# Selective scan and mixture of experts on 8 cores: one layout for dt, step 0 over history and own tokens, later states added onto drives in PSUM, the norm in PSUM, early logits

## The diff under test

dt is computed for all 256 tokens in one layout, channels by tokens, one half of the channels at a time (L + 1 columns with a zero whose log is subtracted). dt and dt*u of the history are then transposed on TensorE where the history sums need them. Step 0 (states 0 and 1) leaves the history sum: VectorE scans history and own tokens together, one scan of 512 columns for each half of the channels, with the decay at the first own token cut by the flag. For steps 1 to 7 VectorE writes the drives into PSUM, TensorE adds the state to the first column of the drives there with one-column matmuls, and the scan reads the drives from PSUM; the copies of the state go. Products are written over X, and TensorE adds them to Y as transposes. The inputs of the norm lie in PSUM, and its reciprocal root is taken by ScalarE (Ln, Exp) instead of GpSimd (pow). Up chunks 0 and 1 are split by GpSimd instead of VectorE; chunks 0 to 3 have a buffer of their own; ScalarE splits gate and up chunk 3 and down chunk 1 later. The logits come ahead of the low half of the first gate chunk. The load of dt_w is issued by ScalarE's queue instead of as the fifth on SyncE's. The counts of the filler matmuls (keep_awake) change.

```diff
-FILL_START, FILL_CHANNELS, FILL_PROJ, FILL_DT, FILL_STEP, FILL_NORM = 6, 2, 1, 2, 1, 11
...
+FILL_START, FILL_CONV, FILL_U, FILL_SOFTPLUS, FILL_DT, FILL_STEP, FILL_NORM = 6, 8, 0, 4, 2, 1, 10
...
+        def drives(s):
+            return ps[:, (s + 1) % 2, :]
...
+            act.dma_start(dtw[:, :], dt_w).then_inc(dtw_in, 16)
...
-            split_low(0)
-            split_low(1)
-
-            pool.wait_ge(x_var, 1)
-            nc.gpsimd.tensor_tensor(rs2[:, :], mv2[:, 1:2], minus_half[:, 0:1], ALU.pow).then_inc(x_rstd, 1)
+            split_low(0, 0, low_gate)
+            split_low(0, 1, low_up_early)
+            split_low(1, 0, low_gate)
+            split_low(1, 1, low_up_early)
...
+            leave(1)
+            leave_both(2)
             diagonals(5)
+            leave_both(3)
+            diagonals(6)
+            leave_both(4)
+            diagonals(7)
...
+            absolute(0)
+            negative_exp(0)
+            absolute(1)
+            log_one_plus(0)
+            negative_exp(1)
+            log_one_plus(1)
...
+            def full_decay(h):
+
+                act.wait_ge(A_ready, 1)
+                act.wait_ge(dt_ready, h + 1)
+                for k in range(PAIR):
+                    ins = nc.scalar.activation(dA0[:, h, k, 1:], dt[:, h, 1:], ACT.Exp,
+                                               scale=Aneg[:, h * NS + k:h * NS + k + 1])
+                ins.then_inc(dA0_ready, 1)
...
-            for c in range(4):
-                split_high(c)
-            for c in range(2):
-                split_high_down(c)
+            split_high(0)
+            act.wait_ge(tg_ready, 1)
+            act.wait_ge(szT_psum, 1)
+            nc.scalar.activation(szT[:, :], pszT, ACT.Identity, scale=tg[:, 0:1]).then_inc(szT_ready, 1)
+            split_high(1)
+            split_high_down(0)
+            split_high(2)
+
+            act.wait_ge(eps_set, 1)
+            act.wait_ge(x_mean, 1)
+            nc.scalar.activation(lv2[:, :], mv2[:, 1:2], ACT.Ln, bias=eps[:, 0:1]).then_inc(x_log, 1)
+            act.wait_ge(x_log, 1)
+            nc.scalar.activation(rs2[:, :], lv2[:, :], ACT.Exp, scale=-0.5).then_inc(x_rstd, 1)
 
...
             silu(0)
-            split_high_down(2)
+            split_high_down(1)
             silu(1)
+            split_high(3)
             for c in range(CHUNKS):
                 keep_hidden(c)
                 if c + 2 < CHUNKS:
                     silu(c + 2)
                 if c + 4 < CHUNKS:
                     split_high(c + 4)
-                if c + 3 < CHUNKS:
-                    split_high_down(c + 3)
+                if c + 2 < CHUNKS:
+                    split_high_down(c + 2)
...
+            def less(h):
+
+                dve.wait_ge(positive_done, h + 1)
+                nc.vector.scalar_tensor_tensor(pv(h), wv[:, h, :], -1.0, rest[:, h, :], ALU.add,
                                                ALU.subtract).then_inc(rest_done, 1)
...
+            def full_drive(h):
+
+                dve.wait_ge(du_ready, h + 1)
+                dve.wait_ge(b0_ready, 1)
+                dve.wait_ge(drives_open, 1)
+                nc.vector.tensor_tensor(
+                    ps[:, h, :].rearrange("p (k t) -> p k t", k=PAIR),
+                    du[:, h, :].unsqueeze(1).to_broadcast([P, PAIR, L]), brow0, ALU.mult).then_inc(driven0, 1)
+
+            def full_scan(h):
+
+                dve.wait_ge(dA0_ready, h + 1)
+                dve.wait_ge(dA_zero, 1)
+                nc.vector.tensor_scalar(dA0[:, h, :, T:T + 1], dA0[:, h, :, T:T + 1], c1("flag"), None,
+                                        ALU.mult).then_inc(dA0_cut, 1)
+                dve.wait_ge(dA0_cut, h + 1)
+                dve.wait_ge(driven0, h + 1)
+                nc.vector.tensor_tensor_scan(X0[:, h, :, :].rearrange("p k t -> p (k t)"),
+                                             dA0[:, h, :, :].rearrange("p k t -> p (k t)"), ps[:, h, :], 0.0,
+                                             ALU.mult, ALU.add).then_inc(scanned0, 1)
...
+            def drive(s):
+
+                dve.wait_ge(b_ready, s // 2 + 1)
+                dve.wait_ge(scanned0, (1, 2)[s != 1])
+                if s > 2:
+                    dve.wait_ge(scanned, s - 2)
+                row = PAIR * (s % 2)
+                nc.vector.tensor_tensor(
+                    drives(s).rearrange("p (k h t) -> p k h t", k=PAIR, h=H),
+                    du[:, :, T:].unsqueeze(1).to_broadcast([P, PAIR, H, T]),
+                    brows(s // 2)[:, row:row + PAIR, :].unsqueeze(2).to_broadcast([P, PAIR, H, T]),
+                    ALU.mult).then_inc(driven, 1)
...
             def scan(s):
-                if s == 0:
-                    dve.wait_ge(dA_zero, 1)
-                dve.wait_ge(dA_ready, PAIR * (s + 1))
-                dve.wait_ge(S_kept, s + 1)
-                if s == 0:
-                    dve.wait_ge(driven_first, 1)
-                else:
-                    dve.wait_ge(driven, s // 2 + 1)
-                n = slice(PAIR * s, PAIR * (s + 1))
-                flat = X[:, n, :, :].rearrange("p k h t -> p (k h t)")
-                nc.vector.tensor_tensor_scan(flat, dA[:, n, :, :].rearrange("p k h t -> p (k h t)"), flat, 0.0,
+                if s == 1:
+                    dve.wait_ge(dA_zero, 2)
+                dve.wait_ge(dA_ready, PAIR * s)
+                dve.wait_ge(S_ready, s)
+                n = slice(PAIR * (s - 1), PAIR * s)
+                nc.vector.tensor_tensor_scan(X[:, n, :, :].rearrange("p k h t -> p (k h t)"),
+                                             dA[:, n, :, :].rearrange("p k h t -> p (k h t)"), drives(s), 0.0,
                                              ALU.mult, ALU.add).then_inc(scanned, 1)
...
+                nc.vector.tensor_tensor(X[:, at:at + n, :, :], X[:, at:at + n, :, :],
+                                        crows[:, row:row + n, :].unsqueeze(2).to_broadcast([P, n, H, T]),
...
+            full_drive(0)
+            full_scan(0)
+            full_drive(1)
+            full_scan(1)
+            drive(1)
+            dve.wait_ge(c_ready, 1)
+            dve.wait_ge(scanned0, H)
+            nc.vector.tensor_tensor(X0[:, :, :, T:], X0[:, :, :, T:],
+                                    crows[:, 0:PAIR, :].unsqueeze(1).to_broadcast([P, H, PAIR, T]),
+                                    ALU.mult).then_inc(prod_done, 1)
+            drive(2)
...
+            nc.vector.tensor_tensor(yz, Y, szT[:, :], ALU.mult).then_inc(yz_ready, 1)
+            dve.wait_ge(yz_ready, 1)
+            dve.wait_ge(xr_in, 16)
+            nc.vector.tensor_tensor(xp, yz, xrs[:, :], ALU.add).then_inc(xp_ready, 1)
+            dve.wait_ge(xp_ready, 1)
+            nc.vector.bn_stats(st2[:, :], xp).then_inc(x_stats, 1)
+            dve.wait_ge(x_stats, 1)
+            nc.vector.bn_aggr(mv2[:, :], st2[:, :]).then_inc(x_mean, 1)
+            dve.wait_ge(x_mean, 1)
+            dve.wait_ge(x_rstd, 1)
+            nc.vector.tensor_scalar(xn[:, :], xp, mv2[:, 0:1], rs2[:, 0:1], ALU.subtract,
+                                    ALU.mult).then_inc(xn_ready, 1)
...
+            keep_awake(7, FILL_CONV)
...
+            def states(s):
+
+                pe.wait_ge(driven, s)
+                for h in range(H):
+                    pe.wait_ge(ED_ready, H * (s - 1) + h + 1)
+                    for k in range(PAIR):
+                        j, n = k * H + h, PAIR * s + k
+                        ins = mm(drives(s)[:, j * T:j * T + 1], ET[:, s - 1, h, k, :], Bh[:, n:n + 1], start=False,
+                                 stop=True, skip_group_check=True)
+                ins.then_inc(S_ready, 1)
+
+            def add_products(s):
+
+                for k in range(PAIR):
+                    pe.wait_ge(prod_done, s + 1 + (k if s == STEPS - 1 else 0))
+                    for h in range(H):
+                        tile = X[:, PAIR * (s - 1) + k, h, :] if s else X0[:, h, k, T:]
+                        ins = mm(Y[:, h * P:(h + 1) * P], tile, ident[:, :], is_transpose=True, start=False,
+                                 stop=True, skip_group_check=True)
+                ins.then_inc(y_added, 1)
...
+            def logits():
+                pe.wait_ge(xnT_kept, H)
+                for k in range(H):
+                    ins = mm(LG, xnT[:, k, :], c2("gate", k * E, E), start=(k == 0), stop=(k == H - 1))
+                ins.then_inc(lg_ready, 1)
...
+                        pe.wait_ge((xhi0_ready, xhi1_ready)[k], 1)
                         mm(bank, xhi[:, k, :], part[:, 0, w, k, :], start=(k == 0), stop=False)
                         mm(bank, xhi[:, k, :], part[:, 1, w, k, :], start=False, stop=False)
-                    pe.wait_ge(xlo_ready, 1)
-                    for k in range(H):
-                        ins = mm(bank, xlo[:, k, :], part[:, 0, w, k, :], start=False, stop=(k == H - 1))
+                    if c == 0 and w == 0:
+                        logits()
+                    for k in reversed(range(H)):
```

(162 more changed lines are left out.)

494 lines of the change are left out of this document (197 added, 297 removed).

## The program it belongs to

```
x = x + tanh(g_xattn) * mamba(ctx, layernorm(x))      # ctx [4,256,128], x [4,256,256]
x = x + tanh(g_ffn)   * moe(layernorm(x))

def mamba(ctx, z):                                    # 256 channels, 16 states
    u  = silu(causal_conv4(ctx @ in_proj_w.T) + conv_b)
    dt_low, B, C = split(u @ x_proj_w.T, [8, 16, 16])
    dt = softplus(dt_low @ dt_proj_w.T + dt_proj_b)
    A  = -exp(A_log)
    for each token t:                                 # 256 tokens, in order
        state = state * exp(dt_t * A) + (dt_t * u_t) * B_t
        y_t   = sum_n state * C_t
    return (y + D * u) * silu(z)

def moe(x):                                           # 32 experts of 96 units, top 8
    w = softmax over the top 8 of (x @ gate_w.T), 0 elsewhere
    h = silu(x @ w_gate) * (x @ w_up) * w             # every expert, masked by w
    return h @ w_down
```

## Baseline

| what | value |
|---|---|
| time, median of 2 runs | 88.17 us (88.02 to 88.32) |
| profiled execution | 87.97 us |
| its span, slowest core (all cores) | 86.2 us (83.5 to 86.2) |
| busy PE / DVE / ACT / POOL | 73.3 / 67.2 / 50.8 / 54.8 us |
| scans L619 (DVE), 8 | 13.9 us, 1733 ns each |
| products L627 (DVE), 7 whole ones | 4.8 us, 680 ns each |
| drives L604 (DVE), 2 of 512 columns and 3 of 1024 | 668 and 1190 ns each |
| copies of a state L634 (DVE), 8 | 1.2 us, 151 ns each |
| dt L578 (DVE), the second one | 2.15 us |
| subtractions L344 and L350 (POOL), 14 | 26.9 us: 8.2 + 3.3 + 8.1 + 7.3 |

### One profiled run, no edit

How to read it: one execution, slowest core, us unless ns; L and a number is a source line. 1 busy time by engine, 2 the same in 40 slices (tenths; PEclk the granted TensorE clock), 3 DMA queues, 4 the chain that set the end, 5 groups by cost and what they waited for, 6 DMA issues and landing times.

```text
span 86.2 us, 1381 instructions; the slowest of 8 cores (83.5 to 86.2 us)
## 1 busy us (share of the span) xinstructions
PE 73.3 (85%) x462; PEld 55.2 (64%) x462; DVE 67.2 (78%) x130; ACT 50.8 (59%) x101; POOL 54.8 (64%) x53
## 2 busy tenths in 40 slices
PE   5799999975999999999555984948999999969970
PEld 2165879953997999999445523615678677546840
DVE  0019899789799999999999567999979589981640
ACT  5043835876699485599993002590789899832400
POOL 2053899393599983352960079960069999999910
PEclk9999999999999999999997599999999999999999
DMA  0979999989999999400000000000000000000001
GB/s 7 277 162 262 311 319 302 339 297 362 339 371 331 334 314 320 200 11 0 0 0 0 0 0 0 0 0 0 0 0 0 8 0 0 0 0 0 0 8 61
DMA packets 2439, 10.63 MB, mean 123 GB/s; under 512 B 376, under 2 KB 888, under 8 KB 2176
## 3 DMA queue, kind: packets, MB, share of 16 engines
q1 hardware_dynamic: 2432, 10.54, 38.3%
HBM read 10.41 MB, written 0.13 MB: 122 GB/s over the span
## 4 chain that ended last, share of the span: by engine, by line
PE 32%; DVE 24%; POOL 22%; issue 7%; DMA 5%; ACT 5%; SPq 2%; DVEq 0%; ACTq 0%; POOLq 0%
DVE X L619 7%; PE ps L866 6%; POOL diagA L350 5%; DMA dtw<-dt_w 5%; POOL ET L344 5%; PE ps L857 4%; POOL Pr L344 4%; PE ps L951 4%; PE ps L837 3%; POOL ET L332 3%; DVE ET L666 3%; DVE dt L578 3%; POOL dA L350 3%; PE ps L763 2%; POOL diagA L297 2%
## 5 line engine op out<-in xcount | busy, mean ns | idle before, releaser
L619 DVE TENSOR_TENSOR_SCAN X<-dA,X 128x516 f32<-128x516 f32 x8 | 13.9, 1733 | 0.3 <-DVE X L634 0.2
L332 POOL TENSOR_TENSOR ET<-ET,duT 128x512 f32<-128x512 f32 x7 | 10.3, 1478 | 5.4 <-ACT ET L419 5.4
L297 POOL TENSOR_TENSOR diagA<-ident,Aneg 128x256 f32<-128x256 f32 x14 | 10.1, 749 | 3.9 <-DVE Aneg L511 3.9
L866 PE MATMUL ps<-ident,Pr 128*128 128x128 f32 x64 | 9.7, 299 | 2.8 <-DVE Pr L627 2.8
L866 PEld LDWEIGHTS ps<-ident,Pr 128*128 128x128 f32 x64 | 8.6, 209 | 3.4 <-DVE Pr L627 3.4
L425 ACT ACTIVATE dA<-dt,Aneg 128x128 f32<-128x128 f32 x32 | 10.1, 394 | 0.8 <-DVE dt L578 0.8
L750 PE MATMUL ps<-zeros 128*128 128x512 bf16 x24 | 9.1, 509 | 0.9 <-POOL zeros L286 0.9
L344 POOL TENSOR_TENSOR ET<-wgu,ET 128x768 f16<-128x768 f32 x4 | 8.2, 2052 | 2.4 <-ACT ET L455 2.4
L857 PE MATMUL ps<-Bh,ET 128*128 128x128 f32 x64 | 8.6, 276 | 1.1 <-DVE ET L640 1.0
L857 PEld LDWEIGHTS ps<-Bh,ET 128*128 128x128 f32 x64 | 8.2, 191 | 2.1 <-issue 1.9
L724 DVE SCALAR_TENSOR_TENSOR hh<-ps,we,sg 128x96 f32<-128x96 f32 x32 | 7.9, 306 | 2.0 <-PE ps L931 2.0
(11 more groups left out here) (148 smaller groups left out, 168.3 us busy)
## 6 DMA issues: line engine op xcount, KB each, us to landing
wgu<-w_gu SPq DMA_DIRECT2D x8, 768.0 KB, 18.0
wd<-w_dn SPq DMA_DIRECT2D x2, 1536.0 KB, 20.6
pk<-first SPq DMA_DIRECT2D x1, 280.0 KB, 3.5
xzs<-xz SPq DMA_DIRECT2D x1, 256.0 KB, 4.9
pk<-later SPq DMA_DIRECT2D x1, 193.0 KB, 4.9
xrs<-xr SPq DMA_DIRECT2D x1, 128.0 KB, 4.7
out<-ob SPq DMA_DIRECT2D x1, 128.0 KB, 1.7
ident<-eye SPq DMA_DIRECT2D x1, 64.0 KB, 3.2
```

The source lines that it names most:

```text
L297: nc.gpsimd.tensor_tensor(diagA[:, h, PAIR * s:PAIR * (s + 1), :], ident[:, :].unsqueeze(1).to_broadcast([P, PAIR, P]), Aneg[:, h * NS + P ...
L332: nc.gpsimd.tensor_tensor(ET[:, s, :, :, :], ET[:, s, :, :, :], duT_pairs, ALU.mult).then_inc(ED_ready, 1)
L619: nc.vector.tensor_tensor_scan(flat, dA[:, n, :, :].rearrange("p k h t -> p (k h t)"), flat, 0.0, ALU.mult, ALU.add).then_inc(scanned, 1)
L866: ins = mm(Y[:, h * P:(h + 1) * P], Pr[:, PAIR * s + k, h, :], ident[:, :], start=False, stop=True, skip_group_check=True)
```

## Expected

VectorE was to bound scans to norm, GpSimd the experts from their second half. The stage gave 4 us and the norm 2; with twelve GpSimd pieces instead of ten, 5.4 us reached the end: 82.8 us, range 79.5 to 86.5.

## On the chip

Faster: a run takes 3.3% less time than it did.

The changed kernel takes 85.33 us (median of 11 runs, 84.88 to 85.90) against 88.26 us (10 runs) in the same comparison: 0.967 of the time, 95% interval 0.9641 to 0.9699. It is faster by 2.9 us. The profiled execution took 85.28 us, with spans of 79.3 to 83.5 us on the eight cores; three cores (0, 2 and 7) end at 82.5 to 83.5 us, five at 79.3 to 80.0. In some executions the cores of one die run longer, at a lower granted clock, than those of the other; the medians given here count these executions, the ratios leave them out.

The account below looks back on a forecast made before the run.

Parts of the forecast that it names:

- Scans from PSUM: Steps' scans on VectorE: drives in PSUM give about 1.25 us each; nine scans need 11.3 us instead of 13.9.
- The dt instruction: The instruction for dt that took 2.15 us beside GpSimd should take 0.5 us.
- 4 us for the stage, the last products at about 42: From first scan to last products: shorter scans, dropped copies and multiplications, less added work; products at 42 instead of 46.2.
- strongest way to the other side: Scans don't speed up, eight slow-clock fillers delay dt by 3 us, GpSimd's pieces take 2.4 us throughout: 89 us.
- The norm: Last products to xn: xn 0.45 us instead of 1.73, GpSimd's power gone, additions become transposes; 2 us saved, ready near 46.4.
- The experts: GpSimd's last twelve pieces take 23.0 us, start 7.5 us after xn at 53.9, end at 76.9, 5.4 us earlier.

## Review

### Why the prediction was right about the gain and 2.5 us too low

The prediction gave 82.8 us with a range of 79.5 to 86.5; 85.33 was measured. The main cause of the gain is the one it named: VectorE's scans read their drives from PSUM and no longer hold up GpSimd, nor GpSimd them; with that alone undone the kernel took 89.64 us. The step that failed is the time up to the last products: its sum held nothing for cores on which TensorE stays at its slow pace, the 1.2 GHz level, until 13 us or later (the late rise). In the spans of the slowest cores (86.2 us before, 83.5 after) the steps gave 2.21 us and the way from the last products to xn's transposes 1.69, the front, up to the first scan of steps 1 to 7, took 1.15 back, and the experts came out even.

- **Scans from PSUM: right, and the main cause.** It said that scan and GpSimd hold each other up in SBUF (1.96 us beside GpSimd, 1.22 alone), and that with the drives in PSUM a scan takes 1.25 us. Measured: 1.218 on average, also in the middle of GpSimd's work. The dt instruction, forecast at 0.5 us, took 0.48. With the scans reading an SBUF tile again and all else as changed, the kernel took 89.64 us, 1.0198 of the kernel before, so this source alone is worth more than the 2.9 us gained. The prediction named both engines but counted only VectorE's side. In that run the scans cost 2.2 us more, and GpSimd's work beside them 6.0 us more (its diagonals 1068 ns instead of 630), so that one scan waited 0.92 us for the states. Another 1.0 us of waiting at the last scan came with TensorE's granted clock at 0.50 and is not contention itself. The Trainium skill, "SBUF — State Buffer", section "Who interferes with whom", says that a VectorE instruction with two SBUF inputs contends with a GpSimd instruction that reads SBUF, and that one with at most one SBUF input, outside the 2-port modes, does not. The trace agrees for the scans, 1536 ns with two SBUF inputs and 1218 with one.
- **"4 us for the stage, the last products at about 42": failed on the cores that set the time.** They came at 45.2 us on core 0. The steps themselves gained 2.21 us, but the first scan of steps 1 to 7 started at 27.38 instead of 26.23. On three of eight cores TensorE stayed at the 1.2 GHz level nearly to the end of eight fillers (matmuls that only keep it busy) ahead of dt's matmuls; these, 0.43 us each, held core 0 until 13.86 although dt's input u was ready at 10.45. The prediction had eight fillers at the slow clock as a part of its strongest way to the other side, with 3 us, but its sum had nothing for them; it happened on the cores that set the time. With nine fillers instead of six before the first input all cores rose early, the first scan of steps 1 to 7 began at 23.06 to 24.53, TensorE's last additions at 41.2 to 42.8 (forecast about 42), and the kernel took 83.16 us (0.9463 of the kernel before, against 0.967). So this step is about 2 of the 2.5 us that the forecast was too low by. Why the rise came late on those cores stays open: two of the three had stood idle ahead of their first input (0.91 and 0.61 us), the third shows no idle time.
- **What the fillers do: not as the prediction had it.** It counted the eight ahead of dt as a plain delay. They do delay dt on a late core: with those eight left out it came 2.45 us earlier there. But they also hold the fast pace through the wait for u on an early core (dt's matmuls 1.97 us with them, 3.50 without), and the kernel took 85.87 us without them. In that run the first scan of steps 1 to 7 came at 25.10 to 26.23 on all cores, and four of them then lost time at the end of the steps: the granted clock was at 0.50 by 40 to 41 us, the last scan waited 1.62 or 1.63 us for the states, and the spans were 83.5 to 83.9 us, against 80.4 to 81.1 on the four whose clock fell later. The kernel before gains nothing that is resolved from nine fillers at the start (87.73 us against 87.94, ratio 0.9966, 0.9912 to 1.002), as six of its eight cores fell back to half pace by dt's matmuls. The Trainium skill, "TensorE: Matmul & The Clock Gate", section "What's actually happening", says "the default state is throttled, and activity releases the throttle". The trace agrees as far as fillers take 0.43 us each from the start and 0.21 after the rise, but on one core of the changed kernel TensorE was busy from 0.88 us on, with no idle time in its rows, and a filler still took 0.43 us at 12.9.
- **The norm: right in sum.** 2 us were forecast from the last products to xn; 2.25 were measured, from 6.26 to 4.01 us (46.22 to 52.48, 45.16 to 49.17). The last additions as transposes gave 0.98 of it (2.09 to 1.11 us) and xn 1.19 (1.73 to 0.54); ScalarE's root in place of GpSimd's power gave about 0.1. Ten fillers at a granted clock of about 0.6 took 0.6 us back, as they ended at 49.77. That xn gains by its input in PSUM is shown on single cores, not in the kernel's time: with the input in SBUF xn took 0.43 to 1.66 us on the eight cores, by where it fell in a GpSimd piece (0.54 or 0.55 on all eight from PSUM), but 0.43 on the slowest, and the kernel took 85.85 us, not told apart from 85.33.
- **The experts: right.** Twelve pieces of GpSimd were to take 23.0 us and to start 7.5 us after xn; they took 22.87 and started 7.59 after it. GpSimd stood idle for 6.57 us ahead of them, as ScalarE split chunk 3 behind the second silu. With that split put back ahead of the norm the kernel took 83.96 us (0.9561 of the kernel before, against 0.967), so the new order costs 1.0 to 1.4 us of what the scans gained, by the ratios or by the times.

### What to carry to other kernels

Where VectorE and GpSimd work side by side for a long stretch, give VectorE's long two-input instructions one operand in PSUM, and count the gain on both engines. When a change puts fillers or other work in front of a late operand, look at TensorE's first rows on every core: the fast pace can come early on some and late on others in one execution, and the core on which it came late sets the time. Work that is deferred behind a wait in one engine's program comes back as idle time and a longer queue on the engine that it feeds.

### What the runs showed that was not expected

- The row of the granted clock reads 0.9 or more in the slices up to 13.9 us on core 0, where a filler of 512 columns took 0.43 us, the 1.2 GHz level. The pace before the first rise is read from durations there, not from that row.
- TensorE rose late on three of eight cores, one idle for 0.91 us before the first input, one for 0.61 and one not at all, and three fillers more (83.16 us) removed it. Core 3, idle for 0.57 us, rose early and then fell back for a while (eight fillers in 3.45 us, granted clock 0.56 from 7 to 10 us).
- The granted clock fell to 0.50 at the end of the steps on every core of the changed kernel. On all eight TensorE had just stood idle for 1.29 or 1.30 us, waiting for a product of VectorE. On core 0, whose row stands below, the clock read 1.00 until 42.0 us, 0.51 in the microsecond after, and 0.60 from 45.2 to 49.8. The kernel before had 0.99 from 41.0 to 46.2 and 0.73 from there to 52.5 on its slowest core. What an early fall costs is seen without the eight fillers (the last scan's wait of 1.62 or 1.63 us); no run fills the gap of 1.29 us, so whether it is the cause stays open.

```profile
40.89 0.40 PE L872 MATMUL ps<-bc,selT 96*128 96x128 bf16 x4 [1.29 <-DVE X L697]
```
